# A fused eight-layer kernel: the recurrent layer's key-query products on four row groups, its value products in column groups, its head norm without a division, and its update of x on GpSimd

## The chip, the cores and the metric

The kernel runs as one program on one core of a Trainium2 chip. The metric is the device time of one execution in microseconds, as a median of several; lower is better. Below, "us" is microseconds. The engines are TensorE (PE in the profile), VectorE (DVE), ScalarE (ACT), GpSimd (POOL) and SyncE (SP).

## What is computed

Eight residual layers act on x (8 batches of 128 tokens by 128 features, fp32): attention, mixture of experts, attention, quantised feed-forward, **recurrent layer**, mixture of experts, attention, ternary feed-forward. Only the fifth is touched. For each batch, with q the normalised x, k and v the context, and 8 heads of 16 features:

```python
log_f_cum = jnp.cumsum(jax.nn.log_sigmoid(fg), axis=-1)
log_fg_mat = log_f_cum[:, :, :, None] - log_f_cum[:, :, None, :]
log_D = jnp.where(ltr, log_fg_mat + ig[:, :, None, :], -jnp.inf)
max_log_D = jnp.max(log_D, axis=-1, keepdims=True)
D = jnp.exp(log_D - max_log_D)
qk = jnp.einsum('bhsd,bhtd->bhst', qh, kh) / jnp.sqrt(jnp.float32(dh))
C = qk * D
normalizer = jnp.maximum(jnp.abs(jnp.sum(C, axis=-1, keepdims=True)), jnp.exp(-max_log_D))
h = jnp.einsum('bhst,bhtd->bhsd', C / (normalizer + EPS_BACKEND), vh)
mean = jnp.mean(h, axis=-1, keepdims=True)
var = jnp.var(h, axis=-1, keepdims=True)
h_norm = (h - mean) / jnp.sqrt(var + EPS_NORM)
h_norm = h_norm * norm_w.reshape(nh, dh)[None, :, None, :]
...
x = x + _L2_xattn_ref(_layernorm(x, axis=-1), ctx_1024, ctx_1024, L2_xattn_igate_w, L2_xattn_igate_b, L2_xattn_fgate_w, L2_xattn_fgate_b, L2_xattn_norm_w)
```

## The kernel before

A tile is one batch: 128 tokens on the partitions, 128 features across. There are eight tiles. Every engine has its own hand-written program; the order on an engine is the order of the code, and engines wait for each other by counted semaphores (`wait_ge`). The helper `tiles(eng, body, ..., lead=2)` writes out tiles 0 and 1, runs tiles 2 to 5 as a hardware loop of two turns with two tiles each, and writes out tiles 6 and 7.

The recurrent layer starts with the gates of all tiles (PE, then a chain of small DVE and ACT instructions on 64 partitions: sums, scans, splits into bf16 pieces). PE then turns `FA` (`L2097`, semaphore `tok_done`) so that ACT can write `a_tok` and `e_tok`. After that each tile passes these steps, for two sets of four heads (`st` is 0 or 1):

- PE `arg` (L2104, L2108, L2109): the exponent of the decay, three bf16 products of 512 columns per set. ACT `decay` (L898): four exponentials per set into `DD`.
- POOL `prep` (L593): q of the tile times a mask of four heads, 128x512, once per set, into `QM`. PE `qk` (L2118): keys (all 128 rows) times `QM`, one fp32 product of 512 columns per set. DVE `decayed` (L1304): product of both, from PSUM and `DD`, into `CC`.
- PE `pv` (L2128): four products of 128 columns per set whose weights are a slice of `VL`, 68 columns wide, in which only one head's values and a column of ones are not zero; they add up in one region of PSUM. ACT `oraw` (L906) copies it to `OL`, PE `back` (L2137) turns it to token-major in `MY`, 17 columns per head: 16 sums of values and the normaliser.
- DVE `heads`: `nrm` (L1316), `nrm2` (L1321), its reciprocal (L1325), values times it (L1329), sum (L1331), centred (L1333), squares and weighting by `norm_w` (L1335, L1336), sum of squares (L1339), `hve` (L1341, semaphore `hve_ready`). POOL `head_rstd` (L599): `hve` to the power -0.5.
- DVE `finish_head` (L1345) and `finish_add` (L1351): product with the result and update of x. They and the statistics for the next layer (L1358, L1362, memsets L1019) stand inside `heads` of the next tile. POOL `rstd_of` (L435, L436, L438) makes the next layer's mean and rstd of the tile before that.

At the layer's end the mixture of experts follows: DVE normalises tiles 0 to 3 (`norm_group`, L1058, four instructions), PE turns them (`moe_xt_group`, L1926) and makes the router scores (L1942) and gate and up products (L1960, L1961); DVE runs the router on them (L1575 to L1611), then `finish(Tile(7))`, two products with the gate (L1620), and `norm_group` for tiles 4 to 7 (L1058 again), for which PE waits with its next L1926.

## Time and profile before

| | |
|---|---|
| runs, median (lowest to highest) | 508.57 us (503.88 to 508.69), 3 runs |
| profiled execution, its own time | 499.63 us |
| its span, first to last instruction | 497.8 us |
| mean granted PE clock | 0.94 |
| busy: PE, DVE, ACT, POOL | 84%, 65%, 44%, 41% of the span |
| loop of the recurrent layer, per tile | 6.75 us |
| recurrent layer's tile steps | about 266 to 324 us of the span |

The profile comes from one execution, which was faster than the three that make up the median. Times in it are counted from the span's start. "Busy" is the union of an engine's instructions; the idle time before an instruction and what released it stand in brackets.

### The profile page before, as it was taken

The page shows a single profiled execution, that of the slowest core. Times are in us where ns is not written, and L with a number is a line of the kernel's source. Part 1 is how long each engine was busy: PE and PEld are TensorE (multiplying, and loading weights), DVE is VectorE, ACT ScalarE, POOL GpSimd, SP SyncE. Part 2 cuts the span into 40 slices and gives each one's busy share as a digit, 9 for nine tenths or more (in the row PEclk, how much of TensorE's full clock was granted, in tenths as well). Part 3 has the DMA queues.
Part 4 walks back from the last instruction along what each step waited for, and adds up shares of the span by engine and source line. Part 5 has one row for each costly group of instructions (what it writes and reads, how often), then busy time and mean ns, then how long its engine had stood idle before and what let it go on. Part 6 is the DMA issues. An engine that isn't in the chain of part 4 may idle for free. (4 is left out here: it accounts for less than half of the span.)

```text
span 497.8 us, 8838 instructions
## 1 busy us (share of the span) xinstructions
PE 416.5 (84%) x2733; PEld 245.5 (49%) x2738; DVE 321.3 (65%) x828; ACT 221.2 (44%) x464; POOL 203.1 (41%) x376
## 2 busy tenths in 40 slices
PE   6799988798999876757966978759999999986965
PEld 5355445455454453237963644525555645435342
DVE  4568863656878746699535688774235478866864
ACT  2355445533355432671323644244333345443666
POOL 3455552337455328052141377441427555533000
PEclk9999999899999998987997999875999999997987
DMA  7920000000000000000000000000000000000001
GB/s 181 228 66 2 0 1 2 0 0 2 1 2 1 0 2 1 1 0 1 0 1 0 2 0 1 1 1 0 1 0 1 1 1 2 0 1 1 0 1 43
DMA packets 16787, 6.87 MB, mean 14 GB/s; under 512 B 8025, under 2 KB 16622, under 8 KB 16750
## 3 DMA queue, kind: packets, MB, share of 16 engines
q1 hardware_dynamic: 16750, 6.41, 5.2%
q8 instruction: 19, 0.31, 0.3%
q14 instruction: 18, 0.15, 0.1%
HBM read 5.88 MB, written 0.52 MB: 13 GB/s over the span
## 5 line engine op out<-in xcount | busy, mean ns | idle before, releaser
L719 ACT ACTIVATE arena<-bank_skq 128x1024 f32<-128x1024 f32 x48 | 49.1, 1024 | 50.8 <-PE bank_skq L1812 50.8
L1487 DVE TENSOR_REDUCE q_tok_max<-bank_nat 128x8 f32<-128x1024 f32 x48 | 56.4, 1215 | 4.5 <-PE bank_nat L1789 4.5
L1812 PE MATMUL bank_skq<-arena 64*128 64x512 f32 x192 | 54.2, 641 | 0.2
L558 POOL TENSOR_TENSOR arena<-arena 128x512 f32<-128x512 f32 x24 | 32.2, 1343 | 52.6 <-DVE arena L1620 31.5
L1620 DVE TENSOR_TENSOR arena<-arena,bank_nat 128x512 f32<-128x512 f32 x24 | 16.3, 687 | 39.4 <-ACT arena L807 32.9
L807 ACT ACTIVATE arena<-bank_nat 128x512 f32<-128x512 f32 x28 | 16.7, 597 | 50.8 <-PE bank_nat L1961 50.8
L1960 PE MATMUL bank_nat<-xn_group_feat,w_gate 128*128 128x512 f32 x56 | 33.2, 678 | 0.0
L1961 PE MATMUL bank_nat<-xn_group_feat,w_up 128*128 128x512 f32 x56 | 31.8, 653 | 0.0
L490 POOL TENSOR_TENSOR arena<-k_feat,headmask 128x512 f32<-128x512 f32 x24 | 25.7, 1069 | 13.6 <-PE bank_nat L1789 10.7
L515 POOL COPY v_placed<-v_tok 128x64 f32<-128x64 f32 (+1 forms) x48 | 9.9, 242 | 49.1 <-PE bank L1827 39.8
L1827 PEld LDWEIGHTS bank<-arena,v_placed 128*32 128x32 f32 x768 | 19.6, 109 | 18.9 <-issue 16.6
L1789 PE MATMUL bank_nat<-arena,q_feat 32*128 32x512 f32 x192 | 28.3, 660 | 0.5 <-ACT q_feat L701 0.5
L1827 PE MATMUL bank<-arena,v_placed 128*32 128x128 f32 x768 | 25.9, 276 | 1.9 <-DVE x_res L1521 1.9
L898 ACT ACTIVATE arena<-bank_nat,a_tok 128x128 f32<-128x128 f32 x64 | 18.2, 368 | 19.1 <-PE bank_nat L2109 18.6
L435 POOL TENSOR_TENSOR var_eps<-mean_var,eps_col 128x1 f32<-128x1 f32 x32 | 6.1, 190 | 46.5 <-DVE mean_var L1031 34.2
L1502 DVE TENSOR_TENSOR arena<-bank,block_mask 128x1024 f32<-128x1024 f32 x16 | 19.6, 1222 | 8.5 <-PE bank L1800 7.8
L593 POOL TENSOR_TENSOR arena<-xn_group_feat,headmask 128x512 f32<-128x512 f32 x16 | 16.8, 1069 | 15.7 <-PE bank_nat L2118 11.9
L1685 PE MATMUL bank_nat<-ident 128*128 128x128 f32 x148 | 19.7, 296 | 2.3 <-POOL warm L424 2.3
L694 ACT ACTIVATE xn_feat<-bank 128x128 f32<-128x128 f32 x24 | 6.6, 277 | 33.6 <-PE bank L1773 33.6
L1685 PEld LDWEIGHTS bank_nat<-ident 128*128 128x128 f32 x148 | 19.0, 211 | 2.3 <-POOL warm L424 2.3
L438 POOL TENSOR_TENSOR rstd<-var_eps,minus_half 128x1 f32 (+1 forms) x32 | 18.3, 571 | 4.4 <-POOL mean L436 3.1
L1961 PEld LDWEIGHTS bank_nat<-xn_group_feat,w_up 128*128 128x128 f32 x56 | 11.9, 212 | 15.9 <-issue 15.9
(346 smaller groups left out, 976.5 us busy)
## 6 DMA issues: line engine op xcount, KB each, us to landing
x_res<-in_x_dram SPq DMA_DIRECT2D x2, 256.0 KB, 3.0
ctx_tok<-in_ctx_dram SPq DMA_DIRECT2D x2, 256.0 KB, 3.3
t_nat<-in_L_ffn_w_dram SPq DMA_DIRECT2D x2, 256.0 KB
w_gate<-in_L_ffn_Wg_dram SPq DMA_DIRECT2D x1, 512.0 KB, 4.2
w_up<-in_L_ffn_Wu_dram SPq DMA_DIRECT2D x1, 512.0 KB, 5.1
w_down<-in_L_ffn_Wd_dram SPq DMA_DIRECT2D x1, 512.0 KB, 4.2
w_gate<-in_L_ffn_w_gate_dram SPq DMA_DIRECT2D x1, 256.0 KB, 3.3
w_up<-in_L_ffn_w_up_dram SPq DMA_DIRECT2D x1, 256.0 KB, 3.6
```

The costliest lines, as they stand in the source:

```text
L438: g.tensor_tensor(T.at(rstd, off), vareps[:, k], halfc[:, :], ALU.pow).then_inc(rstd_ready, 1)
L490: g.tensor_tensor(KM[:, k], kt, hm4[:, :].unsqueeze(2).to_broadcast([P, 4, P]), ALU.mult).then_inc(S["km_ready"], 1)
L558: g.tensor_tensor(H[:, Q % 2, :], HU[:, r % 2, :], WB[:, r % 2, :], ALU.mult).then_inc(S["h_ready"], 1)
L719: s.activation(flat(PTs[:, k, r]), SKQ[:, :], ACT.Exp, scale=ATT_SCALE).then_inc(S["exp_done"], 1)
L1487: last = v.tensor_reduce(top, sc, AX.X, ALU.max)
L1502: v.tensor_tensor(QZ[:, :], qx, blk[:, :].unsqueeze(3).to_broadcast([P, 2, 4, P]), ALU.mult).then_inc(S["qz_ready"], 2)
L1685: mm(bank[:, 0:P], ident[:, :], ident[:, :], start=True, stop=True)
L1789: mm(B[i][:, :], QT[rows, k, :], KM[rows, k].rearrange("p j k -> p (j k)"), start=True, stop=True).then_inc(S["s_done"], 1)
L1812: mm(B[4 + i][:, :], KL[rows, k, r], QZ[rows, r].rearrange("p j q -> p (j q)"), start=True, stop=True).then_inc(S["skq_done"], 1)
L1827: last = mm(MY[32 * c:32 * c + 32, r * P:(r + 1) * P], VM[:, k, r, w:w + 32], PTs[:, k, r, 4 * i + c, :], start=(r == 0 and i == 0), stop= ...
L1960: mm(SC[Q % 2][:, :], Wg[m.m][:, c * P:(c + 1) * P], XT[:, gq, :], start=True, stop=True)
L1961: mm(PT[Q % 2][:, :], Wu[m.m][:, c * P:(c + 1) * P], XT[:, gq, :], start=True, stop=True).then_inc(S["gu_done"], 1)
```

## The change

- `qk`: a set of heads is no longer separated by masks over all 128 rows. `QM` keeps q under a mask of every second head (`pair`, 128x256, one POOL instruction for a tile instead of two of 128x512). PE multiplies 32 rows of the keys by 32 rows of `QM`, four products of 256 columns, each in a row group and a PSUM bank of its own.
- `pv`: weights are 32 columns wide (16 values, a one, zeros); each of eight products goes to a column group of its own, and none adds to another. `OL` and `back` are 128 partitions and 128 columns wide. The PSUM banks are dealt out anew: `arg` writes `OB` and `MK`, `qk` four banks, `pv` `MX`. `DD` and `CC` hold all 8 heads, in two buffers, so `decay` and `decayed` of a whole tile come together (same count and size of instructions).
- `heads`: the values aren't divided by the normaliser. Sum and centring act on the raw values from PSUM, and the epsilon of the variance is multiplied by the square of the normaliser (`nrm_sq`). The reciprocal and the division fall away, one instruction of 128x8 is added. It comes first in a tile's turn, ahead of `decayed`.
- POOL `head_update` takes over the product with the rstd and the update of x from DVE, with two waits on its own steps. The semaphore `hrs_ready` falls away.
- `FA` is turned as soon as it is written (`fa_ready`), and PE runs 20 and 12 idle products around it instead of 16 ahead of it. At the end `back(Tile(7))` stands ahead of `moe_xt_group`.

```diff
                         apart(k)
-                    for st in range(2):
-                        qt = T.at(XT[:, :, :].rearrange("p g (t d) -> p (g t) d", d=P), off).unsqueeze(1).to_broadcast([P, 4, P])
-                        g.tensor_tensor(QM[:, k, st], qt, hm8[:, 4 * st:4 * st + 4].unsqueeze(2).to_broadcast([P, 4, P]),
-                                        ALU.mult).then_inc(S["qm_ready"], 1)
-                def head_rstd(T, off=0):
+                    qt = T.at(XT[:, :, :].rearrange("p g (t d) -> p (g t) d", d=P), off).unsqueeze(1).to_broadcast([P, 2, P])
+                    g.tensor_tensor(QM[:, k], qt, pair[:, :].unsqueeze(2).to_broadcast([P, 2, P]),
+                                    ALU.mult).then_inc(S["qm_ready"], 1)
+                def head_update(T, off=0):
                     n = T.t + off
                     pool.wait_ge(S["hve_ready"], C + n + 1)
-                    g.tensor_tensor(hrs[:, :], hve[:, :], half8[:, :], ALU.pow).then_inc(S["hrs_ready"], 1)
+                    steps.mark(g.tensor_tensor(hrs[:, :], hve[:, :], half8[:, :], ALU.pow))
+                    steps.settle()
+                    steps.mark(g.tensor_tensor(hn[:, :].rearrange("p (h d) -> p h d", d=16),
+                                               hw[:, :].rearrange("p (h d) -> p h d", d=16),
+                                               hrs[:, :].unsqueeze(2).to_broadcast([P, 8, 16]), ALU.mult))
+                    steps.settle()
+                    x = T.at(X, off)
+                    g.tensor_tensor(x, x, hn[:, :], ALU.add).then_inc(x_new, 1)
...
                 prep(Tile(0))
-                tiles(pool, body, steps, 4, lead=2)
+                tiles(pool, body, steps, 8, lead=2)
                 rstd_of(5, Tile(6))
-                head_rstd(Tile(7))
...
-                steps.mark(v.tensor_tensor(FA[64:P, :], FC[r, :], MC[r, :], ALU.add))
+                v.tensor_tensor(FA[64:P, :], FC[r, :], MC[r, :], ALU.add).then_inc(S["fa_ready"], 1)
...
                     n, m = T.t + off, T.t + off - 1
-                    o = MY[:, 0:136].rearrange("p (h d) -> p h d", d=17)
+                    o = MY[:, 0:2 * P].rearrange("p (h x) -> p h x", x=32)
                     b16 = lambda ap: ap[:, :].unsqueeze(2).to_broadcast([P, 8, 16])
-                    if before:
-                        finish_head(T, off - 1)
                     dve.wait_ge(S["backl_done"], C + n + 1)
                     steps.mark(v.tensor_reduce(nrm[:, :], o[:, :, 16:17], AX.X, ALU.max, apply_absolute_value=True))
-                    steps.settle()
-                    if before:
-                        finish_add(T, off - 1)
+                    steps.mark(v.tensor_reduce(hs[:, :], o[:, :, 0:16], AX.X, ALU.add))
+                    steps.settle()
                     steps.mark(v.scalar_tensor_tensor(nrm2[:, :], nrm[:, :], 1e-6, T.at(etok_eps, off), ALU.add, ALU.max))
-                    steps.settle()
+                    steps.mark(v.scalar_tensor_tensor(hc[:, :, :], b16(hs), -1 / 16, o[:, :, 0:16], ALU.mult, ALU.add))
+                    steps.settle()
+                    steps.mark(v.tensor_tensor(hq[:, :, :], hc[:, :, :], hc[:, :, :], ALU.mult))
+                    steps.mark(v.scalar_tensor_tensor(nrm_sq[:, :], nrm2[:, :], LN_EPS, nrm2[:, :], ALU.mult, ALU.mult))
                     if before:
                         finish_stats(T, off - 1)
-                    steps.mark(v.reciprocal(nri[:, :], nrm2[:, :]))
-                    steps.settle()
+                    steps.settle()
+                    steps.mark(v.tensor_reduce(hv[:, :], hq[:, :, :], AX.X, ALU.add))
+                    steps.mark(v.tensor_tensor(hw[:, :], hc[:, :, :].rearrange("p h d -> p (h d)"), nw[:, :], ALU.mult))
                     if before:
                         finish_mean(T, off - 1)
-                    steps.mark(v.tensor_tensor(hb[:, :, :], o[:, :, 0:16], b16(nri), ALU.mult))
-                    steps.settle()
-                    steps.mark(v.tensor_reduce(hs[:, :], hb[:, :, :], AX.X, ALU.add))
-                    steps.settle()
-                    steps.mark(v.scalar_tensor_tensor(hc[:, :, :], b16(hs), -1 / 16, hb[:, :, :], ALU.mult, ALU.add))
-                    steps.settle()
-                    steps.mark(v.tensor_tensor(hq[:, :, :], hc[:, :, :], hc[:, :, :], ALU.mult))
-                    steps.mark(v.tensor_tensor(hw[:, :], hc[:, :, :].rearrange("p h d -> p (h d)"), nw[:, :], ALU.mult))
-                    steps.settle()
-                    dve.wait_ge(S["hrs_ready"], C + n)
-                    steps.mark(v.tensor_reduce(hv[:, :], hq[:, :, :], AX.X, ALU.add))
-                    steps.settle()
-                    v.tensor_scalar(hve[:, :], hv[:, :], 1 / 16, LN_EPS, ALU.mult, ALU.add).then_inc(S["hve_ready"], 1)
...
-                    for st in range(2):
-                        u = 2 * T.t + st
-                        if not (T.last and st == 1):
-                            decayed(u + 1, (st + 1) % 2)
-                        if st == 0 and T.last:
-                            next_norm()
-                        if st == 0 and not T.first:
-                            heads(T, -1, before=T.has_two_before)
+                    if T.last:
+                        next_norm()
+                    if not T.first:
+                        heads(T, -1, before=T.has_two_before)
+                    if not T.last:
+                        decayed(T, 0, 1)
...
-                keep_warm(SC[0], 16)
+                keep_warm(SC[0], 20)
+                pe.wait_ge(S["fa_ready"], C + 1)
+                tr(MX[:, 2 * P:3 * P], FA[:, :], ident[:, :]).then_inc(S["tok_done"], 1)
+                keep_warm(SC[0], 12)
                 pe.wait_ge(S["nm_ready"], C + 1)
-                tr(MX[:, 2 * P:3 * P], FA[:, :], ident[:, :]).then_inc(S["tok_done"], 1)
                 pe.wait_ge(consts, 10)
                 pe.wait_ge(rec_const, 2)
...
-                def qk(T, u, st, off=0):
+                def qk(T, off=0):
                     n, k = T.t + off, (T.k + off) % 2
-                    if st == 0:
-                        pe.wait_ge(S["ctk_ready"], C + n + 1)
-                    pe.wait_ge(S["qm_ready"], C + u + 1)
-                    pe.wait_ge(S["cc_ready"], C + u - 1)
-                    mm(PT[st][:, :], CTk[:, k, :], QM[:, k, st].rearrange("p j s -> p (j s)"), start=True,
-                       stop=True).then_inc(S["qk_done"], 1)
-                def pv(T, u, st, off=0):
-                    n, k = T.t + off, (T.k + off) % 2
-                    if st == 0:
-                        pe.wait_ge(S["ol_evac"], C + n)
-                        pe.wait_ge(S["vl_ready"], C + n + 1)
-                    pe.wait_ge(S["cc_ready"], C + u + 1)
-                    for j in range(4):
-                        last = mm(OB[0:68, st * P:(st + 1) * P], VL[:, k, st, 68 * j:68 * j + 68], CC[:, st, j, :],
-                                  start=(j == 0), stop=(j == 3))
-                    last.then_inc(S["pvl_done"], 1)
+                    pe.wait_ge(S["ctk_ready"], C + n + 1)
+                    pe.wait_ge(S["qm_ready"], C + n + 1)
+                    for st in range(2):
+                        pe.wait_ge(S["cc_ready"], C + 2 * n + st - 1)
+                        for i in (2 * st, 2 * st + 1):
+                            rows = slice(32 * i, 32 * i + 32)
+                            last = mm(B[i][:, 0:2 * P], CTk[rows, k, :], QM[rows, k].rearrange("p g s -> p (g s)"), start=True,
+                                      stop=True)
+                        last.then_inc(S["qk_done"], 1)
+                def pv(T):
+                    n, k = T.t, T.k
+                    pe.wait_ge(S["ol_evac"], C + n)
+                    pe.wait_ge(S["vl_ready"], C + n + 1)
+                    for st in range(2):
+                        pe.wait_ge(S["cc_ready"], C + 2 * n + st + 1)
+                        for c in range(4):
+                            h = 4 * st + c
+                            last = mm(MX[32 * c:32 * c + 32, st * P:(st + 1) * P], VL[:, k, h, :], CC[:, k, h, :],
+                                      start=True, stop=True)
+                        last.then_inc(S["pvl_done"], 1)
...
                 def body(T):
-                    for st in range(2):
-                        u = 2 * T.t + st
-                        if not (T.last and st == 1):
-                            arg(T, u + 1, (st + 1) % 2, (st + 1) // 2)
-                            qk(T, u + 1, (st + 1) % 2, (st + 1) // 2)
-                        if st == 0 and not T.first:
-                            back(T, -1)
-                        pv(T, u, st)
-                arg(Tile(0), 0, 0)
-                qk(Tile(0), 0, 0)
+                    if not T.last:
+                        arg(T, 0, 1)
+                        arg(T, 1, 1)
+                    if not T.first:
+                        back(T, -1)
+                    if not T.last:
+                        qk(T, 1)
+                    pv(T)
+                arg(Tile(0), 0)
                 pe.wait_ge(S["nm_ready"], C + 2)
+                arg(Tile(0), 1)
+                qk(Tile(0))
                 tiles(pe, body, lead=2)
+                back(Tile(7))
                 moe_xt_group(moes[1], 0)
```

How the order moves, at three places. On DVE in the tiles written out behind the loop, from the end of one tile's `decayed` on, before:

```order
L1345 TENSOR_TENSOR h_normed<-h_weighted,h_rstd 128x128
L1316 TENSOR_REDUCE normalizer<-bank 128x8
L1351 TENSOR_TENSOR x_res<-x_res,h_normed 128x128
L1321 SCALAR_TENSOR_TENSOR normalizer_eps<-normalizer,e_tok_eps 128x8
L1019 MEMSET spare 128x1
L1358 BN_STATS bn_stat<-x_res 128x6
L1325 RECIPROCAL normalizer_inv<-normalizer_eps 128x8
```

and in the changed kernel:

```order
L1327 TENSOR_REDUCE normalizer<-bank 128x8
L1328 TENSOR_REDUCE h_sum<-bank 128x8
L1330 SCALAR_TENSOR_TENSOR normalizer_eps<-normalizer,e_tok_eps 128x8
L1331 SCALAR_TENSOR_TENSOR h_centred<-h_sum,bank 128x128
L1333 TENSOR_TENSOR h_squares<-h_centred 128x128
L1334 SCALAR_TENSOR_TENSOR normalizer_sq_eps<-normalizer_eps 128x8
L1026 MEMSET spare 128x1
L1350 BN_STATS bn_stat<-x_res 128x6
L1338 TENSOR_REDUCE h_var_sum<-h_squares 128x8
```

The product with the rstd and the update of x have left DVE; the statistics of x (BN_STATS) now stand behind the squares and wait for GpSimd's update. On POOL at the same place, tile 6 and on, before:

```order
L593 TENSOR_TENSOR arena<-xn_group_feat,headmask 128x512 x2
L435 TENSOR_TENSOR var_eps<-mean_var,eps_col 128x1
L436 COPY mean<-mean_var 128x1
L438 TENSOR_TENSOR rstd<-var_eps,minus_half 128x1
L599 TENSOR_TENSOR h_rstd<-h_var_eps,minus_half 128x8
```

and in the changed kernel:

```order
L592 TENSOR_TENSOR arena<-xn_group_feat,head_in_pair 128x256
L435 TENSOR_TENSOR var_eps<-mean_var,eps_col 128x1
L436 COPY mean<-mean_var 128x1
L438 TENSOR_TENSOR rstd<-var_eps,minus_half 128x1
L599 TENSOR_TENSOR h_rstd<-h_var_eps,minus_half 128x8
L601 TENSOR_TENSOR h_normed<-h_weighted,h_rstd 128x128
L606 TENSOR_TENSOR x_res<-x_res,h_normed 128x128
```

Two instructions of 128x128 are new behind the power, and x is complete only after them. On PE where the layer ends, before:

```order
L2128 MATMUL bank_skq<-arena,v_placed_l 68x128 x8
L1926 MATMUL bank<-ident,xn_all 128x128 x4
L2137 MATMUL bank<-ident,ol_raw 128x68 x2
L1942 MATMUL bank_skq<-w_router,xn_group_feat 128x16 x4
L1960 MATMUL bank_nat<-xn_group_feat,w_gate 128x512
```

and in the changed kernel:

```order
L2126 MATMUL bank<-arena,v_placed_l 32x128 x8
L2135 MATMUL bank<-ident,ol_raw 128x128 x2
L1915 MATMUL bank<-ident,xn_all 128x128 x4
L1931 MATMUL bank_skq<-w_router,xn_group_feat 128x16 x4
L1949 MATMUL bank_nat<-xn_group_feat,w_gate 128x512
```

The last tile's turn to token-major (`ol_raw`) is now ahead of the turn of the experts' first group.

## Rows read from the trace of the kernel before

**Rows 1.** Stretches: us, length, busy (instructions) of PE, PEld, DVE, ACT, POOL; granted clock

```profile
286.56:293.31 6.75, 5.50 (x27) 3.19 (x28) 5.68 (x18) 2.84 (x12) 4.89 (x7) 1.00 0.00 0
264.00:266.00 2.00, 0.48 (x1) 0.36 (x3) 2.00 (x5) 0.02 (x1) 0.00 (x0) 0.52 0.00 0
88.00:92.00 4.00, 2.03 (x13) 0.92 (x12) 2.99 (x11) 2.19 (x4) 0.83 (x1) 1.00 0.00 0
```

**Rows 2.** Timeline of DVE, one tile of the loop: start, length, instruction, [idle before]

```profile
286.56 0.17 DVE L1341 TENSOR_SCALAR h_var_eps<-h_var_sum 128x8 f32<-128x8 f32 x1
286.81 1.29 DVE L1304 SCALAR_TENSOR_TENSOR arena<-bank_nat,arena 128x512 f32<-128x512 f32 x2
...
288.49 0.29 DVE L1345 TENSOR_TENSOR h_normed<-h_weighted,h_rstd 128x128 f32<-128x128 f32 x1 [0.39 <-POOL h_rstd L599]
...
289.00 0.82 DVE L1351 TENSOR_TENSOR x_res<-x_res,h_normed 128x128 f32 x1
...
289.75 1.00 DVE L1321 SCALAR_TENSOR_TENSOR normalizer_eps<-normalizer,e_tok_eps 128x8 f32<-128x8 f32 x1
...
292.46 0.29 DVE L1335 TENSOR_TENSOR h_squares<-h_centred 128x128 f32<-128x128 f32 x1
...
293.31 0.17 DVE L1341 TENSOR_SCALAR h_var_eps<-h_var_sum 128x8 f32<-128x8 f32 x1
```

**Rows 3.** Timeline of POOL in the same tile

```profile
286.81 1.65 POOL L599 TENSOR_TENSOR h_rstd<-h_var_eps,minus_half 128x8 f32<-128x8 f32 x1 [0.72 <-DVE h_var_eps L1341]
...
288.57 2.16 POOL L593 TENSOR_TENSOR arena<-xn_group_feat,headmask 128x512 f32<-128x512 f32 x2
...
291.69 0.19 POOL L435 TENSOR_TENSOR var_eps<-mean_var,eps_col 128x1 f32<-128x1 f32 x1 [0.96 <-DVE mean_var L1362]
...
292.17 0.67 POOL L438 TENSOR_TENSOR rstd<-var_eps,minus_half 128x1 f32 x1 [0.17 <-POOL mean L436]
```

**Rows 4.** Timeline of PE and ACT in the same stretch

```profile
285.57 1.14 ACT L898 ACTIVATE arena<-bank_nat,a_tok 128x128 f32<-128x128 f32 x4 [0.29 <-PE bank_nat L2109]
...
287.56 1.09 PE L2128 MATMUL bank_skq<-arena,v_placed_l 128*68 128x128 f32 x8 [0.37 <-DVE arena L1304]
...
289.74 1.12 PE L2118 MATMUL bank_nat<-arena,ctx_key 128*128 128x512 f32 x2 [0.43 <-POOL arena L593]
```

**Rows 5.** Groups of POOL instructions by line and shape: count, busy us, mean ns

```profile
L500 POOL TENSOR_TENSOR arena<-k_feat,group_side 128x256 f32<-128x256 f32 x24 | 14.7, 612 | 0.7 <-PE bank_skq L1812 0.4
L521 POOL TENSOR_TENSOR x_res<-x_res,b_out 128x128 f32<-128x128 f32 x8 | 3.6, 456 | 0.0
```

**Rows 6.** Timeline of PE in the first attention layer: row groups, then column groups

```profile
62.96 1.14 PE L1789 MATMUL bank_nat<-arena,q_feat 32*128 32x512 f32 x8
...
65.51 0.75 PE L1827 MATMUL bank<-arena,v_placed 128*32 128x128 f32 x20
```

**Rows 7.** Timeline of the layer's start

```profile
262.31 0.28 DVE L1278 TENSOR_TENSOR arena<-arena 64x128 f32<-64x128 f32 x1
...
265.47 0.48 PE L2097 MATMUL bank<-ident,arena 128*128 128x128 f32 x1 [4.35 <-DVE nm_third_by_head L1297]
...
279.70 0.17 DVE L1341 TENSOR_SCALAR h_var_eps<-h_var_sum 128x8 f32<-128x8 f32 x1
```

**Rows 8.** Timeline of the layer's end and the start of the experts

```profile
318.80 0.17 DVE L1341 TENSOR_SCALAR h_var_eps<-h_var_sum 128x8 f32<-128x8 f32 x1
...
323.94 0.22 DVE L1575 TENSOR_REDUCE r_max<-bank_skq 128x4 f32<-128x64 f32 x1
...
328.03 0.20 DVE L1611 CAST w_split<-w_rest 128x64 bf16<-128x64 f32 x1
...
330.43 3.17 DVE L1058 TENSOR_SCALAR xn_all<-x_res,mean,rstd 128x128 f32<-128x128 f32 x4
330.52 2.48 POOL L558 TENSOR_TENSOR arena<-arena 128x512 f32<-128x512 f32 x2 [0.20 <-DVE arena L1620]
...
333.65 1.12 PE L1926 MATMUL bank<-ident,xn_all 128*128 128x128 f32 x4 [2.75 <-DVE xn_all L1058]
```

105 lines of the change are left out of this document (52 added, 53 removed).

## The prediction

> **What bounds the kernel now.** I read three views: the table of stretches, to see how full each engine is in the recurrent layer; the timelines of DVE, POOL and PE over one tile of its loop, to see who waits for whom; and the timeline of the layer's two ends, since the loop's gain has to come out there.
>
> The page says that PE is busy for 84% of the span, and half of the change works on PE. In the loop that is misleading. One tile takes 6.75 us, with PE busy 5.50, DVE 5.68, POOL 4.89 and ACT 2.84 [rows 1]; none is full. DVE's timeline shows the ring. `hve` of a tile is done at 286.73 (286.56 + 0.17). Two `decayed` follow, 1.29, then DVE waits 0.39 for POOL's power L599. Then come L1345, the update of x L1351, which takes 0.82, and L1321, an instruction of 128x8, which takes 1.00. The next `hve` is done at 293.48, 6.75 later [rows 2]. Nothing in this ring waits for PE: PE waits for DVE before the value products (0.37) and for POOL's masked q before L2118 (0.43) [rows 4]. L1351 and L1321 are slow because of a neighbour: POOL's two L593 run from 288.57 to 290.73 [rows 3], L1321 ends at 290.75, and L1351 ends at 289.82, just behind the first L593, which ends at about half of the 2.16. Beside its 0.29 for a size of 128x128 (as L1345), L1351 loses 0.53, and L1321 with 0.17 for its size (as L1341) loses 0.83.
>
> At the layer's end the chain stays on DVE: `hve` of tile 6 at 318.97, the router from 323.94 to 328.23, then L1058 from 330.43 to 333.60, for which PE waits 2.75 with L1926 [rows 8]. From there PE's own work sets the time, so every microsecond by which L1058 comes earlier should stay to the end.
>
> **PE's part, at no price and no gain in the loop.** A tile has two L2118 of 1.12 each (two records each) and two groups of L2128 of 1.09 [rows 4], 4.4 in all. In the shape of the change, four products of 512 columns in row groups (eight records) take 1.14, half of it for 256 columns, 0.57; 20 records in column groups take 0.75, so 16 take 0.60 [rows 6]. The turns are as many as now, some 0.1 longer. So PE saves about 3.2 and keeps between 2.3 (5.50 less 3.2) and 3.0 a tile, if the tails of its groups no longer overlap. Since the ring doesn't run through PE, this alone is worth nothing. If the groups did not overlap at all, PE would have about 4.5, still under the 5.4 below. ACT keeps its two sets of 1.14 [rows 4], with copies about 3.
>
> **DVE's part.** L1345 (0.29), L1351 (0.82), the reciprocal, the division and one settled step leave it, and the wait of 0.39 too. What is left of `heads` is eight steps of about 0.32 (0.29 and a gap, as L1335 [rows 2]) less one or two that overlap, 2.5, and two `decayed`, 1.3: 3.8 a tile. That would be the period if nothing else came.
>
> **POOL's part is the new ring.** DVE's statistics of a tile now wait until POOL has made x, and POOL's order is: masked q, rstd of the tile before, power, product, update. Starting at the moment at which x of a tile is complete:
>
> 1. POOL: the spacer and the masked q, 0.19 + 0.61 (128x256 as L500 [rows 5]), done at 0.85. DVE beside it: statistics 0.1 to 0.39, sum of squares to 0.71; the weighting has two inputs in SBUF, as L1321 and L1351 had when they were held, and comes at 0.85 to 1.14; BN_AGGR is done at 1.3, `hve` at 1.5.
> 2. POOL: rstd, from L435 to the end of L438, 292.84 less 291.69 = 1.15 [rows 3], with 0.1 to notice the semaphore: 2.55.
> 3. The power L599, 1.65 [rows 3]: 4.2. `hve` has been waiting for it since 1.5.
> 4. A wait on its own step, 0.17 as before L438 [rows 3]; the product. No row has 128x128 with a broadcast; half of L500's 0.61 is 0.31, the whole update L521 is 0.46 [rows 5]. I take 0.38, as this one too has two inputs but one of them small: 4.75.
> 5. 0.17 again and the update, 0.46 as L521, the same instruction on x [rows 5]: 5.4.
>
> So the period goes from 6.75 to **5.4 us**, and POOL is the bound. The ends: 5.1 if the masked q holds nobody and the product costs 0.31; about 6.0 if every wait of POOL on itself is as long as the 0.39 that DVE had.
>
> What is late next: nothing on DVE (3.8), PE (up to 3.0) or ACT (3). `back` of a tile is behind two `arg` on PE and needs only `oraw`, so it is ready before DVE gets there.
>
> **The Trainium skill on the port.** The two held instructions ended with L593 [rows 2, 3]. "SBUF — State Buffer", section "Who interferes with whom", says that a DVE instruction with two SBUF inputs and a GpSimd one that reads SBUF exclude each other for the whole length of whichever came first. On L593 the trace agrees. L1335, squares of an SBUF tile, ran 0.29 from 292.46 inside the power L438, 292.17 to 292.84 [rows 2, 3]: here the row disagrees, and the row decides. By the rule the result would be the first rival below.
>
> **The start.** Until the first maxima are spread by head, at about 265.4, DVE's chain is the same. Then PE has stood still for 4.35 us ahead of L2097, and works at half clock (0.52 in 264 to 266) [rows 1, 7]. The change fills that gap with `FA` (ready at 262.59 [rows 7]) and 12 idle products, so PE goes on at full clock from about 265.8 (the last idle product ends a little after the wait). The first `arg` is done at 266.5; two tiles of ACT's work, 2.9 each, bring `oraw` of tile 0 at 272.3; `back` and `heads` without statistics (0.5 and 2.1) give `hve` of tile 0 at **275.0 instead of 279.87** [rows 7]. x of tile 0 follows 2.9 later (0.1, 1.65, 0.17, 0.38, 0.17, 0.46), `hve` of tile 1 1.5 after that, at **279.5 instead of 286.73**.
>
> **The sum.** `hve` of tile 6 comes five periods later, 279.5 + 27.0 = 306.5 instead of 318.97 [rows 8]: 12.4 earlier. Then x of tile 6 is complete 3.9 later and `hve` of tile 7 1.3 after that, 5.2, where the router began after 4.97: 0.2 is given back. The turn of the experts' first group is now behind `back` of tile 7, but that and ACT's copy and router scores are done some 3.5 us after `hve` of tile 6, under the 5.2. The router takes its 4.3, during which POOL makes x of tile 7 (x of tile 6 at 3.9, then rstd, power, product and update, 5.2 from there: 9.1, the router ends at 9.5). Then statistics, two L1620, L1058 beside L558 as now [rows 8]. Saved: **12.2 us**. Against the profiled execution's 499.63 that is 487.4. That execution lay 9 us under the median of 508.57, whose runs span 4.8; I take the same difference from the median: 508.57 - 12.2 = **496.4 us**. What this kernel's measurement can tell from no change is about 1%, 5 us.
>
> **Rivals.**
>
> *The port lock holds throughout.* The power then keeps DVE's small two-input steps (normaliser, later the squares) until 4.2, they hold POOL's product and update by turns, and each tile gains 0.3 to 0.9 us: period 5.7 to 6.3. Five periods and the start give 7.5 to 10.5 us saved, 498 to 501. For: L1321 and L1351. Against: L1335. Chance 0.17.
>
> *POOL is no bound.* If DVE's statistics and the chain on POOL overlap better than I wrote down (the masked q has been made earlier, the product is cheap, the power starts before the rstd's end), the period falls towards DVE's 3.8, say 4.4: 5 more saved, 491.5. Against: the order on POOL is fixed, rstd ahead of the power. Chance 0.13.
>
> *PE falls to half clock.* With 2.3 to 3.0 of 5.4 it is busy 43 to 55%. A stretch with 2.03 of 4.00 us kept clock 1.00 [rows 1], but that was a short one. At half clock PE needs 5.6 to 6.0 a tile, it becomes the bound with its waits for `decayed` at some 6.4, and six tiles lose 1.0 each: 6 saved, 502.5. Since it would then be nearly always busy, the clock should come back in between. Chance 0.15.
>
> *Slower: DVE and POOL take strict turns.* Place: the loop. If every POOL instruction, the power of 1.65 included, excludes nearly all of DVE's, a tile takes the sum of both, 3.8 + 4.8 = 8.6 us (POOL: 0.8, 1.15, 1.65, 0.38, 0.46, waits 0.34). Six periods are 51.6 instead of 39.1, less 4.9 at the start: 7.6 slower, 516. It would decide from a period of about 7.6. Against: DVE's `decayed` ran its 1.29 beside L599 [rows 2, 3]. Chance 0.04.
>
> *The change doesn't do what it says:* the groups on PE don't overlap; worked out above, it moves nothing.
>
> **Numbers.** The forecast, with a period of 5.1 to 6.0, has 0.51 and spans 493 to 500. The range takes in the lock and most of the clock case and of the faster case: 489 to 503.5. Faster by over 1% (under 503.5): 0.51 + 0.17 + 0.13 + 0.09 of the clock case = 0.90. Within 1%: 0.06. Slower: 0.04.
>
> **What would show it.** In the changed profile: `hve` (now L1343) every 5.4 us; POOL without idle time in the loop but for short waits, the chain L435, L438, L599, L601, L606 back to back; DVE waiting for POOL's L606 ahead of its statistics by 1 us or more; PE busy about half, waiting for `hve`; clock 1.00 from 264 on. The forecast is wrong if L601 or L606 takes over 0.6, if DVE's two-input steps lie at the length of the power, if clock is 0.50 in the loop, or if L1065 for tiles 4 to 7 comes less than 10 us earlier.

## The result, and the profile after

| | before | changed |
|---|---|---|
| median of four runs each, side by side | 506.23 us (502.85 to 508.69) | 484.16 us (481.33 to 488.12) |
| a second comparison, 17 and 6 runs | 504.42 us (499.29 to 508.14) | 483.30 us (481.77 to 487.06) |
| profiled execution: own time, span, granted clock | 499.63, 497.8, 0.94 | 486.46, 484.7, 0.91 |

The changed kernel is faster: ratio 0.957 [0.947, 0.968], in the second comparison 0.960 [0.954, 0.966], which is 20.3 us (17.4 to 23.3). The prediction said 496.4 (489.0 to 503.5), 12.2 us saved. The sign was right; the size was not, and the time lies below the range, and below the 491.5 of the fastest rival.

The page of the changed kernel first: PE has lost 10.5 us of busy time, DVE 15.5, and the shares (84 and 65% before) have hardly moved, so they tell nothing of where the time went.

```profile
span 484.7 us, 8935 instructions
PE 406.0 (84%) x2802; PEld 240.7 (50%) x2802; DVE 305.8 (63%) x805; ACT 219.8 (45%) x464; POOL 197.5 (41%) x384
```

POOL's timeline over one good tile of the loop, with DVE's `hve` between, answers to [rows 3]. This is the ring that was foretold: masked q (0.61 instead of 2.16), rstd, power, product, update.

```profile
285.71 0.16 DVE L1334 SCALAR_TENSOR_TENSOR normalizer_sq_eps<-normalizer_eps 128x8 f32<-128x8 f32 x1
286.66 0.17 DVE L1343 SCALAR_TENSOR_TENSOR h_var_eps<-h_var_sum,normalizer_sq_eps 128x8 f32<-128x8 f32 x1
286.81 0.19 POOL L435 TENSOR_TENSOR var_eps<-mean_var,eps_col 128x1 f32<-128x1 f32 x1 [1.81 <-DVE mean_var L1354]
...
287.82 1.65 POOL L599 TENSOR_TENSOR h_rstd<-h_var_eps,minus_half 128x8 f32<-128x8 f32 x1
289.54 0.40 POOL L601 TENSOR_TENSOR h_normed<-h_weighted,h_rstd 128x128 f32<-128x128 f32 x1
290.14 0.45 POOL L606 TENSOR_TENSOR x_res<-x_res,h_normed 128x128 f32 x1 [0.19 <-POOL h_normed L601]
...
290.69 0.61 POOL L592 TENSOR_TENSOR arena<-xn_group_feat,head_in_pair 128x256 f32<-128x256 f32 x1
291.68 0.17 DVE L1343 SCALAR_TENSOR_TENSOR h_var_eps<-h_var_sum,normalizer_sq_eps 128x8 f32<-128x8 f32 x1
291.83 0.19 POOL L435 TENSOR_TENSOR var_eps<-mean_var,eps_col 128x1 f32<-128x1 f32 x1 [0.53 <-DVE mean_var L1354]
```

From `hve` to `hve` (L1343, 286.66 to 291.68) it takes 5.02 us. But L435 waits 1.81 in one turn and 0.53 in the next: the loop isn't even. Its six intervals are 4.03, 6.30, 5.02, 7.17, 4.81 and 4.71. PE's timeline shows why; it answers to [rows 4].

```profile
277.03 0.38 PE L2135 MATMUL bank<-ident,ol_raw 128*128 128x128 f32 x2
280.08 0.80 PE L2113 MATMUL bank_nat<-arena,ctx_key 32*128 32x256 f32 x8 [2.67 <-POOL arena L592]
280.81 1.08 PE L2126 MATMUL bank<-arena,v_placed_l 128*32 128x128 f32 x16
281.83 0.61 PE L2096 MATMUL bank_skq<-causal,identb 128*128 128x512 bf16 x1
...
285.11 0.71 PE L2113 MATMUL bank_nat<-arena,ctx_key 32*128 32x256 f32 x8 [0.54 <-issue]
285.75 0.64 PE L2126 MATMUL bank<-arena,v_placed_l 128*32 128x128 f32 x16
286.33 0.39 PE L2096 MATMUL bank_skq<-causal,identb 128*128 128x512 bf16 x1
```

The key products wait 2.67 us for POOL's masked q, which now stands behind `head_update` on POOL. PE has nothing to do meanwhile. Then the same instructions take longer: the value products 1.08 instead of 0.64, `arg` 0.61 instead of 0.39. The table of stretches has the clock, as in [rows 1]: 1.00 while PE stands still, 0.50 afterwards.

```profile
278.00:280.00 2.00, 0.00 (x0) 0.00 (x0) 1.51 (x7) 1.34 (x6) 1.82 (x5) 1.00 0.01 4
282.00:284.00 2.00, 2.00 (x6) 0.67 (x5) 0.27 (x1) 0.88 (x3) 1.73 (x3) 0.50 0.00 0
294.00:296.00 2.00, 2.00 (x6) 0.82 (x5) 0.04 (x1) 0.92 (x4) 1.73 (x5) 0.50 0.00 0
```

At the layer's end DVE's group of four now runs ahead of POOL's L558 and takes 1.11 instead of 3.17, and PE's L1915 no longer waits for it, where it waited 2.75 [rows 8]. Of these 2.06 us 1.1 are gained: the group starts 0.94 later behind `hve` of tile 7 (7.51 instead of 6.57), as DVE waits 1.12 for ACT ahead of the last product with the gate (L1609).

```profile
320.49 1.11 DVE L1065 TENSOR_SCALAR xn_all<-x_res,mean,rstd 128x128 f32<-128x128 f32 x4
321.37 2.59 POOL L558 TENSOR_TENSOR arena<-arena 128x512 f32<-128x512 f32 x2 [2.18 <-ACT arena L823]
321.77 1.11 PE L1915 MATMUL bank<-ident,xn_all 128*128 128x128 f32 x4
```

So that every kernel below can be compared, I cut each profile at six events: the first instruction that spreads the maxima by head (DVE, 264.13 before), `hve` of tile 0, of tile 6, of tile 7, the end of the second group of `xn_all`, and the first `x_largest` of the feed-forward layer behind the experts. "Saved" is the sum of all five parts against before's 184.1; the last column is the timed ratio, in microseconds of the runs of before beside it. `warm_to_end` isn't in the table, as its profile is of an execution slower than its others.

| kernel | start | six tiles | tile 7 | end | experts | saved in the profile | saved by the times (95%) |
|---|---|---|---|---|---|---|---|
| before | 15.7 | 39.1 | 5.1 | 9.6 | 114.6 | | |
| forecast | 10.9 | 31.5 | 5.2 | 9.6 | 114.6 | 12.2 | |
| changed | 10.3 | 32.0 | 4.6 | 8.5 | 112.3 | 16.4 | 20.3 (17.4 to 23.3) |
| start_only | 13.0 | 39.1 | 5.1 | 8.5 | 114.6 | 3.8 | 4.7 (2.6 to 6.9) |
| pe_part | 11.0 | 32.9 | 5.1 | 9.4 | 112.8 | 12.9 | 16.2 (13.3 to 19.2) |
| pe_part_mask | 11.0 | 39.3 | 5.1 | 8.5 | 110.6 | 9.6 | 9.4 (6.6 to 12.2) |
| pe_as_before | 13.2 | 38.6 | 4.6 | 8.2 | 112.3 | 7.2 | 9.1 (6.6 to 11.5) |
| update_dve | 10.3 | 30.9 | 5.1 | 9.4 | 112.0 | 16.4 | 19.9 (16.6 to 23.2) |
| division_kept | 11.0 | 35.6 | 4.6 | 8.0 | 109.6 | 15.3 | 17.8 (15.2 to 20.5) |
| q_one_ahead | 10.3 | 28.5 | 4.6 | 8.5 | 112.8 | 19.4 | 21.0 (18.4 to 23.7) |
| q_one_ahead_warm | 10.3 | 29.5 | 4.6 | 8.1 | 109.6 | 22.0 | 22.2 (19.4 to 25.0) |

The parts repeat to 0.3 us in a second profile of before and to 0.1 in one of the changed kernel. What lies ahead of the first event does not: it took 264.1 and 269.2 us in the two profiles of before and 262.9 to 269.1 in those of the other kernels in the table, with the same code but for the idle products, which begin just before that event.

### The profile page after: what moved, and what is told of

It reads as the page before. It is cut to its first block, busy times and chain, and to the rows that moved or that the text cites. A ratio compares the mean times of both kernels' runs of the same rounds, so it can differ in the third digit from the quotient of the medians.

```text
span 484.7 us, 8935 instructions
## 1 busy us (share of the span) xinstructions
PE 406.0 (84%) x2802; PEld 240.7 (50%) x2802; DVE 305.8 (63%) x805; ACT 219.8 (45%) x464; POOL 197.5 (41%) x384
## 4 chain that ended last, share of the span: by engine, by line
PE 60%; DVE 18%; ACT 7%; issue 7%; POOL 5%; SPq 1%; DMA 1%; POOLq 0%; DVEq 0%; ACTq 0%
PE bank_skq L1801 10%; PE bank_nat L1949 5%; PE bank L1816 5%; PE bank_nat L1950 5%; PE bank_nat L1778 4%; PE bank_skq L1973 3%; PE bank L2011 3%; PE bank L1973 2%; PE bank L1767 2%; PE bank L1836 2%; POOL h_rstd L599 2%; PE bank_skq L1962 2%; PE bank L1825 2%; DVE xn_all L1065 1%; PE bank L1762 1%
## 5 line engine op out<-in xcount | busy, mean ns | idle before, releaser
L558 POOL TENSOR_TENSOR arena<-arena 128x512 f32<-128x512 f32 x24 | 32.2, 1347 | 50.0 <-DVE arena L1609 30.6
L1609 DVE TENSOR_TENSOR arena<-arena,bank_nat 128x512 f32<-128x512 f32 x24 | 16.4, 687 | 38.6 <-ACT arena L815 37.4
L490 POOL TENSOR_TENSOR arena<-k_feat,headmask 128x512 f32<-128x512 f32 x24 | 25.8, 1073 | 13.6 <-PE bank_nat L1778 12.5
L1950 PE MATMUL bank_nat<-xn_group_feat,w_up 128*128 128x512 f32 x56 | 30.6, 628 | 0.0
L1816 PEld LDWEIGHTS bank<-arena,v_placed 128*32 128x32 f32 x768 | 19.6, 109 | 18.9 <-issue 16.6
L1674 PE MATMUL bank_nat<-ident 128*128 128x128 f32 x180 | 24.8, 302 | 2.2 <-POOL warm L424 2.2
L1674 PEld LDWEIGHTS bank_nat<-ident 128*128 128x128 f32 x180 | 24.0, 217 | 2.2 <-POOL warm L424 2.2
L435 POOL TENSOR_TENSOR var_eps<-mean_var,eps_col 128x1 f32<-128x1 f32 x32 | 6.1, 192 | 44.1 <-DVE mean_var L1038 34.1
L907 ACT ACTIVATE arena<-bank_skq,a_tok 128x128 f32<-128x128 f32 x64 | 17.7, 381 | 5.8 <-PE bank_skq L2101 2.9
L1950 PEld LDWEIGHTS bank_nat<-xn_group_feat,w_up 128*128 128x128 f32 x56 | 12.1, 215 | 16.2 <-issue 16.2
L438 POOL TENSOR_TENSOR rstd<-var_eps,minus_half 128x1 f32 (+1 forms) x32 | 17.8, 558 | 4.0 <-POOL mean L436 2.7
L1500 DVE RECIPROCAL rden<-bank 128x16 f32<-128x16 f32 x24 | 6.2, 258 | 20.0 <-PE bank L1825 19.7
```

Source lines behind the costliest of these rows:

```text
L490: g.tensor_tensor(KM[:, k], kt, hm4[:, :].unsqueeze(2).to_broadcast([P, 4, P]), ALU.mult).then_inc(S["km_ready"], 1)
L558: g.tensor_tensor(H[:, Q % 2, :], HU[:, r % 2, :], WB[:, r % 2, :], ALU.mult).then_inc(S["h_ready"], 1)
L1674: mm(bank[:, 0:P], ident[:, :], ident[:, :], start=True, stop=True)
L1816: last = mm(MY[32 * c:32 * c + 32, r * P:(r + 1) * P], VM[:, k, r, w:w + 32], PTs[:, k, r, 4 * i + c, :], start=(r == 0 and i == 0), stop= ...
L1950: mm(PT[Q % 2][:, :], Wu[m.m][:, c * P:(c + 1) * P], XT[:, gq, :], start=True, stop=True).then_inc(S["gu_done"], 1)
```

## The experiments

**Both kernels once more.** `before_again` and `after_again` are the two kernels unchanged.

> The kernel before, unchanged, against itself. Theory A (the profiled execution of before was a lucky one: 499.63 where the runs lie at 503 to 509, with a granted clock of 0.94; ordinary executions lose 5 to 9 us in stretches at half clock, outside the recurrent layer as well as in it): the new profile shows a mean clock of 0.90 to 0.92, a time of 503 to 509, and the loop of the recurrent layer still at 6.75 us a tile. Theory B (the recurrent layer of before is itself slower in ordinary executions, and the change gains the whole 22 us there): the layer, from the first spread maxima to the normalised second group of the experts, takes clearly more than the 69.5 us of the first profile. Ratio 1.00 in both.

> The changed kernel, unchanged, for a second profile and a narrower interval. If the true gain is the 12 to 14 us that the two profiles show, the ratio is 0.972 to 0.976; if it is the 22 us of the first comparison, 0.957. In the profile: h_var_eps every 4.6 to 5.0 us where the clock is full and every 6.3 to 7.2 where PE fell to half clock in the wait for the masked q.

`before_again` had a ratio of 0.997 [0.992, 1.001], so a difference of 1% can be told, and 0.5% hardly. Its median is 500.56, that of the runs of before beside it 504.42. These 27 executions of one kernel lie between 499.3 and 508.1 us, those under 501 at a granted clock of 0.93 to 0.94, those over 505 at 0.90 to 0.91. The profile of `before_again` has a span of 504.5 us at 0.906, where the first had 497.8 at 0.94, but its recurrent layer takes 69.7 us and the loop 6.75 a tile again, so theory B is refuted. Theory A holds only in part: seven of its ten executions lie under 502, so the first profile was no rare case. The stretch of the first 100 us, which the change doesn't touch, shows it, here in the first profile and then in the second:

```profile
0.00:100.00 100.00, 84.75 (x613) 47.27 (x613) 61.31 (x192) 45.67 (x93) 42.68 (x106) 0.98 0.24 60
```

```profile
0.00:100.00 100.00, 83.81 (x609) 46.82 (x610) 58.67 (x181) 44.92 (x93) 41.64 (x105) 0.91 0.24 60
```

The Trainium skill, "TensorE: Matmul & The Clock Gate", section "Part 1: The HAM clock gate", says that how many products run at the lower clock differs from one run of a kernel to the next; these two stretches (0.98 and 0.91 for the same code) agree.

The ratio of `after_again`, 0.960, is nearer to the 0.957 of the first comparison than to the 0.972 to 0.976 of the two profiles, and its six intervals are those of the first profile to 0.01 us.

**PE's part alone.** `pe_part` has the new products, their order, the small masked q and the new layer ends; the division and the update of x stay on DVE as before. It undoes this of the changed kernel (core of it):

```diff
-                def head_update(T, off=0):
+                def head_rstd(T, off=0):
...
-                    steps.mark(g.tensor_tensor(hrs[:, :], hve[:, :], half8[:, :], ALU.pow))
-                    steps.settle()
...
+                    g.tensor_tensor(hrs[:, :], hve[:, :], half8[:, :], ALU.pow).then_inc(S["hrs_ready"], 1)
...
+                    steps.mark(v.reciprocal(nri[:, :], nrm2[:, :]))
...
+                    steps.mark(v.tensor_tensor(hb[:, :, :], o[:, :, 0:16], b16(nri), ALU.mult))
```

> The PE part alone: row groups, column groups, banks, the order of a tile and the two ends as in the changed kernel; the head norm divides by the normaliser and DVE makes the product with the rstd and the update of x, as before. My theory (the loop was bound by a ring through DVE and POOL, which PE isn't part of): most of the loop's gain is gone but for the port waits of the two large masks (0.5 to 1 us a tile), so about 6 us a tile, and 8 to 10 us of the gain are left with the start: 0.98. Rival (PE's work bounded the loop): 0.96 to 0.97, as the whole change.

Measured: 487.56 us, ratio 0.968 [0.962, 0.974], 16 of the 20 us. The loop runs at 5.46 to 5.54 a tile. The prediction had called this part worth nothing there; the theory above missed too (about 6 us a tile and 0.98), and the time fell where its rival, PE's shorter work, had put it. The time alone can't tell the two theories apart; the profile and the next run do. Timeline of POOL and DVE over the place of [rows 2, 3]:

```profile
283.35 0.69 POOL L593 TENSOR_TENSOR arena<-xn_group_feat,head_in_pair 128x256 f32<-128x256 f32 x1
283.79 0.40 DVE L1356 TENSOR_TENSOR x_res<-x_res,h_normed 128x128 f32 x1
284.11 0.15 DVE L1326 SCALAR_TENSOR_TENSOR normalizer_eps<-normalizer,e_tok_eps 128x8 f32<-128x8 f32 x1
```

The update takes 0.40 instead of 0.82, the normaliser 0.15 instead of 1.00. That is 1.27 of the 1.28 us between 6.75 and 5.47. The masked q is 0.69 long instead of 2.16 and over before DVE gets to the normaliser.

**The same with the large mask.** If that is the cause, POOL writing two masks of 128x512 must bring it back though PE keeps its short products. `pe_part_mask` is `pe_part` with:

```diff
-                    g.tensor_tensor(QM[:, k], qt, pair[:, :].unsqueeze(2).to_broadcast([P, 2, P]),
-                                    ALU.mult).then_inc(S["qm_ready"], 1)
...
+                    for half in range(2):
+                        last = g.tensor_tensor([QM2, QM][half][:, k], qt, pair[:, :].unsqueeze(2).to_broadcast([P, 4, P]), ALU.mult)
+                    last.then_inc(S["qm_ready"], 1)
```

> The PE part alone (division and update of x on DVE), but GpSimd makes the masked q in two products of 128x512 a tile, as before; the first is not used, and half of the second is. Theory: the loop of the PE part runs at 5.48 us a tile instead of 6.75 because DVE's update of x and its normaliser step no longer wait at the port for two large products of GpSimd, 0.53 and 0.83; with the large products the loop returns to 6.6 to 6.8 a tile, 7 to 8 us more than the PE part, ratio about 0.983. Rival (PE's shorter work gave the loop's gain): the loop stays at 5.5.

Measured: 494.78 us, 0.981 [0.976, 0.987]; the tiles are back at 6.74 and 6.90. Timeline of a tile of 6.74:

```profile
293.44 2.16 POOL L595 TENSOR_TENSOR arena<-xn_group_feat,head_in_pair 128x512 f32<-128x512 f32 x2
293.88 0.82 DVE L1359 TENSOR_TENSOR x_res<-x_res,h_normed 128x128 f32 x1
294.62 1.00 DVE L1329 SCALAR_TENSOR_TENSOR normalizer_eps<-normalizer,e_tok_eps 128x8 f32<-128x8 f32 x1
```

These are the 0.82 and 1.00 of [rows 2], to the hundredth, with PE's short products. In the tiles of 6.90 the update alone takes 1.06, and the normaliser's maximum comes 0.75 later, since it waits for PE. So the loop's gain in `pe_part` comes from POOL's shorter instruction: without it, the shorter products gain nothing. That is shown for the loop; the mask's other price, PE waiting for it, has the same sign. The reverse is not shown: no run has the short mask with the old products, with which PE is busy 5.50 us of a tile [rows 1], more than the 5.47 that `pe_part` takes, so the shorter products may well be needed to reach it. "SBUF — State Buffer", section "Who interferes with whom", in the Trainium skill says that a DVE instruction with two SBUF inputs and a GpSimd one that reads SBUF exclude each other for the whole length of the first; L1329, which ends 0.02 after L595, agrees.

**PE's part undone.** `pe_as_before` is the changed kernel with products, masks and columns as before (the value products of it):

```diff
-                            last = mm(MX[32 * c:32 * c + 32, st * P:(st + 1) * P], VL[:, k, h, :], CC[:, k, h, :],
-                                      start=True, stop=True)
+                            last = mm(MX[0:68, st * P:(st + 1) * P], VL[:, k, st, 68 * c:68 * c + 68], CC[:, k, h, :],
+                                      start=(c == 0), stop=(c == 3))
```

> The changed kernel with the key and value products, their masks and tile shapes as before (masked q of four heads in two products of 128x512 on GpSimd, 68 columns of weights a head), and the rest as changed: no division, update of x on GpSimd, two sets of heads together, both ends. Theory: GpSimd's ring grows by 1.5 us of masks to about 6.2 to 6.5 a tile and PE has 4.3 to 4.7 of work after it; the time is within 3 us of before minus the start's 5: ratio 0.98 to 0.99. Rival (DVE's shorter work is what gained): 0.965 to 0.97.

Measured: 496.21 us, 0.982 [0.977, 0.987], 9 of 20 us; 6.9 to 7.05 in four of the six tiles, where 6.2 to 6.5 were expected. With the division gone and the update on POOL, the loop is no shorter than before. The wait has moved to the next instructions with two SBUF inputs:

```profile
287.15 2.08 POOL L593 TENSOR_TENSOR arena<-xn_group_feat,headmask 128x512 f32<-128x512 f32 x2
287.38 0.96 DVE L1334 TENSOR_TENSOR h_squares<-h_centred 128x128 f32<-128x128 f32 x1
288.26 1.00 DVE L1335 SCALAR_TENSOR_TENSOR normalizer_sq_eps<-normalizer_eps 128x8 f32<-128x8 f32 x1
```

**Update on DVE.** `update_dve` is the changed kernel, product and update back on DVE (`finish_head`, `finish_add`), the division still gone.

```diff
-                def head_update(T, off=0):
+                def head_rstd(T, off=0):
...
+                    steps.mark(v.tensor_tensor(hn[:, :].rearrange("p (h d) -> p h d", d=16),
...
+                    v.tensor_tensor(x, x, hn[:, :], ALU.add).then_inc(x_new, 1)
```

> The changed kernel with the product and the update of x back on DVE; GpSimd makes only the power. My theory (POOL is the new bound at 5.0 a tile): DVE's ring is hve, power 1.65, product, update, statistics and the rest, 0.1 + 1.65 + 0.1 + 0.3 + first steps 0.5 + 0.3 + statistics to hve 1.5 = 4.4 to 4.7, so the same or 2 us faster than the changed kernel. Rival (moving the update to GpSimd is what gained): 3 to 6 us slower than the changed kernel.

Measured: 483.61 us, 0.961 [0.954, 0.967], not told apart from the changed kernel. The loop takes 5.28 a tile, not the 4.4 to 4.7 expected. DVE now waits for the power:

```profile
286.85 0.29 DVE L1344 TENSOR_TENSOR h_normed<-h_weighted,h_rstd 128x128 f32<-128x128 f32 x1 [1.27 <-POOL h_rstd L598]
...
287.56 0.29 DVE L1350 TENSOR_TENSOR x_res<-x_res,h_normed 128x128 f32 x1
```

x is complete at 287.85, 1.03 after the power's end (286.82); on POOL it was 1.12 after it (289.47 to 290.59). The path is about as long either way, and the time that the move frees on DVE isn't wanted there. The sums are equal in the profile (16.4), but not the parts: the six tiles are 1.1 shorter with the update on DVE, where the masked q no longer stands behind it, and tile 7 and the end are 1.4 longer.

**The start alone.** `start_only` is the kernel before with `fa_ready` and the idle products:

```diff
-                keep_warm(SC[0], 16)
+                keep_warm(SC[0], 20)
+                pe.wait_ge(S["fa_ready"], C + 1)
+                tr(MX[:, 2 * P:3 * P], FA[:, :], ident[:, :]).then_inc(S["tok_done"], 1)
+                keep_warm(SC[0], 12)
                 pe.wait_ge(S["nm_ready"], C + 1)
-                tr(MX[:, 2 * P:3 * P], FA[:, :], ident[:, :]).then_inc(S["tok_done"], 1)
```

> The kernel before with the start of the change alone: FA is turned as soon as it is written, with 20 and 12 idle products on PE. Theory: the first products run at full clock; from the first spread maxima to the first h_var_eps it takes 13.5 to 14.5 us instead of 15.7, the loop stays at 6.75, and the time falls by 1 to 2 us, ratio 0.996 to 0.998. Rival (the start's whole 5.5 us comes from this): 10.3 us to the first h_var_eps, ratio 0.989.

Measured: 501.60 us, 0.991 [0.986, 0.995]: 4.7 us, at the edge of what can be told, of which the profile has 2.7 at the start and 1.1 at the end. That is more than expected (13.0 us to the first `hve` instead of 13.5 to 14.5); the rival, with 10.3, is refuted. The clock in the stretch from 264 to 272 is 1.00. The other 2.7 of the changed kernel's start (10.3 against 13.0) come with the rest of the change: `pe_as_before`, which has the idle products and the old forms, has 13.2, and `pe_part` and `division_kept`, with the new forms and the division, have 11.0, so 0.7 of it goes with the division.

The 1.1 at the end were gained with the old order there. DVE's group of four took 3.17 beside POOL's L558 in before and 2.12 here; in `update_dve`, which has the new order, it took 3.05 and nothing was gained:

```profile
332.73 2.12 DVE L1058 TENSOR_SCALAR xn_all<-x_res,mean,rstd 128x128 f32<-128x128 f32 x4
```

```profile
316.88 3.05 DVE L1057 TENSOR_SCALAR xn_all<-x_res,mean,rstd 128x128 f32<-128x128 f32 x4
317.11 2.48 POOL L558 TENSOR_TENSOR arena<-arena 128x512 f32<-128x512 f32 x2 [0.33 <-ACT arena L815]
```

So the length of this group goes with when L558 starts, 0.09 and 0.23 us after it in before and `update_dve`, 0.53 in `start_only` and 0.88 in the changed kernel. The new order of the layer's end is neither needed for the gain nor enough for it.

**The division alone.** `division_kept` is the changed kernel with reciprocal and division in `heads`, and sum and centring behind them, one step after the other:

```diff
+                    steps.mark(v.reciprocal(nri[:, :], nrm2[:, :]))
+                    steps.settle()
+                    steps.mark(v.tensor_tensor(hb[:, :, :], o[:, :, 0:16], b16(nri), ALU.mult))
```

> The changed kernel with the division by the normaliser kept (reciprocal, product, sum and centring on the divided values, one step after the other), the update still on GpSimd. Theory: in the loop the longer DVE chain lies ahead of the wait for GpSimd's x, so it costs only where DVE has no slack: the six intervals grow by 0 to 4 us, ratio 0.960 to 0.968. Rival (the division is what gained over the PE part): the full 0.6 to 0.9 us in each of eight tiles, ratio 0.970 or more.

Measured: 487.53 us, 0.965 [0.959, 0.970]; the changed kernel has 0.960 [0.954, 0.966] in another comparison, so the division's price, 2.5 us by the two ratios, isn't settled by the times. The profile has 4.3 more in start and loop (0.7 and 3.5) and 2.7 less in the experts; the 3.5 lie within the 0 to 4 expected.

**The masked q ahead of the update.** In `q_one_ahead` POOL makes it two tiles ahead, so PE no longer waits for `head_update`. `q_one_ahead_warm` adds six idle products a tile, and `warm_to_end` has five and 11 more ahead of the last `back`.

```diff
-                    if not T.last:
-                        prep(T, 1)
+                    if T.has(2):
+                        prep(T, 2)
```

```diff
+                    if T.has(-2):
+                        pe.wait_ge(S["ol_evac"], C + T.t)
+                        for _ in range(6):
+                            mm(MX[:, 3 * P:4 * P], ident[:, :], ident[:, :], start=True, stop=True)
```

> The changed kernel, with GpSimd making the masked q two tiles ahead instead of one, so that it no longer stands behind the update of x for which it need not wait. Theory: PE's stand of 2.7 us a tile ahead of the key products, and the half clock that follows it, come from this order; without them POOL's ring of about 4.7 to 5.0 us a tile is left, the six intervals of h_var_eps add up to 28 to 30 us instead of 32.0, and the time falls by 2 to 4 us against the changed kernel. Rival: PE then waits as long for the head norm, falls to half clock all the same, and nothing changes.

> The same, with six idle products of 128 columns (1.4 us a tile) on PE ahead of the turn to token-major. Theory: the clock stays at 1.00 through the layer and the six intervals are 28 to 29 us. If the clock was full without them, they cost nothing or some tenths; if they delay the turn, each tile loses up to 1.4 us and the six intervals reach 34.

> Masked q two tiles ahead, five idle products a tile, and eleven more ahead of the last tile's turn to token-major, where PE stands for 3.0 us and falls to half clock for the experts' first products. Theory: clock 1.00 until the experts, their first products take half as long but lie beside DVE's router, so only what PE bounds after it gains: 0 to 2 us against the kernel with six idle products a tile, ratio 0.950 to 0.956. Rival: the clock falls later instead, in the wait for the second group, and nothing is gained.

Measured: 482.91 (0.958 [0.953, 0.964]), 481.25 (0.956 [0.951, 0.962]) and 484.14 us (0.956 [0.951, 0.962]). None is told apart from the changed kernel by its interval, so the 2 to 4 us expected of `q_one_ahead` aren't shown by the times; `q_one_ahead_warm` has the lowest median of all. The profiles show the loop. With q ahead it is even, 5.0 a tile behind a first interval of 4.03, and 28.5 for six instead of 32.0, as the theory had it:

```profile
282.04 0.17 DVE L1344 SCALAR_TENSOR_TENSOR h_var_eps<-h_var_sum,normalizer_sq_eps 128x8 f32<-128x8 f32 x1
283.15 1.51 PE L2114 MATMUL bank_nat<-arena,ctx_key 32*128 32x256 f32 x8 [0.45 <-DVE arena L1317]
284.59 1.08 PE L2127 MATMUL bank<-arena,v_placed_l 128*32 128x128 f32 x16
287.04 0.17 DVE L1344 SCALAR_TENSOR_TENSOR h_var_eps<-h_var_sum,normalizer_sq_eps 128x8 f32<-128x8 f32 x1
288.15 1.21 PE L2114 MATMUL bank_nat<-arena,ctx_key 32*128 32x256 f32 x8
```

PE still falls to the lower clock (1.08 for the value products, as above), but starts early enough that it costs nothing. Keeping it at the higher one (0.95 of full speed from 274 to 306) makes the loop no faster, 29.5. No run keeps the clock up and leaves the masked q behind the update, so how the two long turns of the changed kernel divide into wait and lower clock isn't separated.

The clock at which PE reaches the experts does count. The first 10 us after the second `xn_all` group, in before, in the changed kernel and in `q_one_ahead_warm`, have PE nearly as busy and clocks of 0.50, 0.67 and 1.00.

```profile
333.60:343.60 10.00, 9.28 (x27) 6.19 (x28) 3.84 (x23) 4.61 (x6) 0.47 (x1) 0.50 0.01 2
```

```profile
321.60:331.60 10.00, 8.85 (x29) 5.59 (x29) 4.41 (x23) 5.21 (x7) 3.62 (x3) 0.67 0.00 0
```

```profile
316.69:326.69 10.00, 8.85 (x42) 5.45 (x42) 5.20 (x26) 6.29 (x9) 4.27 (x4) 1.00 0.01 2
```

In the next 10 us it is 0.88, 0.99 and 1.00, and the experts take 114.6, 112.3 and 109.6 us. Time lost to the lower clock, 10 times what is missing to 1.00 in both stretches, is 6.2, 3.4 and 0: differences of 2.8 and 3.4 where the experts differ by 2.3 and 2.7. The other profiles fall in line: 0.50 and 0.87 with 114.6 us (`before_again`, `start_only`), 0.67 or 0.68 and then 0.98 to 1.00 with 112.0 to 112.8 (five more), 0.83 and 1.00 with 110.6 (`pe_part_mask`), 1.00 and 1.00 with 109.6 (`division_kept`). The last two have no idle products in the loop, so it isn't shown that those of `q_one_ahead_warm` are what brought PE there at 1.00.

## Why the prediction was wrong

The failed step is in the sum "Saved: 12.2 us", behind the loop. It held for the loop's end (`hve` of tile 6 relative to the first event: 12.5 earlier, foretold 12.4), by two errors that cancelled, and missed what follows: tile 7 was put at 0.2 given back and gained 0.5; "L1058 beside L558 as now" was put at no gain and gained 1.1; and "From there PE's own work sets the time" took that work to be as long as before, where it became 2.3 us shorter with PE at a higher clock. The sum gave these last two terms nothing, without a reason. The prediction's own sign of being wrong, a clock of 0.50 in the loop, came as well.

- **The start, forecast 4.9: 5.5.** Right in mechanism and nearly in size.
- **The loop, forecast 7.6 for six tiles: 7.1.** POOL's ring is what was described, and a step without disturbance takes 4.7 to 5.0, not 5.4: L435 starts 1.24 after x is complete instead of at 1.4, and what follows it runs with less between the instructions. Three of the terms: product 0.40 (forecast 0.38), update 0.45 (0.46), power 1.65. Against it stand two steps of 6.3 and 7.2. That nothing is late next on PE was wrong: PE's key products wait 2.67 for the masked q, which I had counted as 0.85 of POOL's ring without asking who waits for it. The rival "PE falls to half clock" then came true in part. Two errors cancelled.
- **"Since the ring doesn't run through PE, this alone is worth nothing."** Wrong, and this would have misled anyone who wanted to know which part to make. I had found the 0.53 and 0.83 that L593 costs DVE [rows 2, 3], and credited their end to moving the update. But PE's part shrinks L593, and does it alone (`pe_part`, `pe_part_mask`). The move to POOL, which I took for the heart of the change, is worth nothing measurable (`update_dve`). That holds for the order of the change: with the masked q two tiles ahead and the update on POOL the six tiles take 28.5, 2.4 less than in `update_dve`, and no run has that order with the update on DVE.
- **"If the groups did not overlap at all, PE would have about 4.5."** This sum is wrong. Eight records of 256 columns and 16 of 128 are as many columns as the old products have, so nothing would be saved and 5.5 would be left, over the 5.4 of POOL's ring. The old forms show it: PE is busy 5.1 to 5.4 us of a tile in `pe_as_before`. The groups did overlap, so it cost nothing.
- **Tile 7, forecast 0.2 given back: 0.5 gained.** It is the same ring, 4.6 instead of 5.2.
- **The end "as now": 1.1 gained.** L1065 no longer runs beside L558, 1.11 instead of 3.17. When L558 starts is a matter of timing: `start_only` gained 1.1 with the old order, `update_dve` nothing with the new one. Where a slow instruction owes its length to a neighbour, a shift of either is a term of its own.
- **The experts, forecast nothing: 2.3 gained,** with PE there at a higher clock, in line with the other profiles. The row for it was to be had: 0.50 in the first 10 us of the stage in before.
- **The baseline.** These add up to 16.4. I set the saving of one profile against a median of three runs, 508.57; over 17 runs the median is 504.4, so 2 to 4 us of the miss are that. And the range came from the terms of one profile, while executions of the same kernel lie 5 us apart.

16.4 is 1 us under the interval of the times, and 3.9 under its middle. The two pairs of profiles differ by 13.1 and 19.3 in span, on either side of it, and all of that scatter lies ahead of the recurrent layer and behind the experts, in code that is the same. Behind the experts no gain is seen: 49.4 to 51.8 us in all twelve profiles, on average 50.5 in the three with before's layer (`start_only` counted with them) and 50.6 in the other nine. Both profiled executions of the changed kernel, 486.46 and 487.06, lie above its medians of 484.16 and 483.30. So its usual execution is 2 to 4 us faster than the profiled ones, about what is missing; where, ahead of the layer or at a clock with which the experts take less than 112.3, stays open.

The rival of a port lock that includes the power is refuted. In the changed kernel DVE's squares, with two inputs in SBUF, take 0.29 inside the power (287.82 to 289.47), while beside the update L606 L1334 takes 0.42 instead of 0.16, to the end of L606:

```profile
278.77 0.49 POOL L606 TENSOR_TENSOR x_res<-x_res,h_normed 128x128 f32<-128x128 f32 x1
278.87 0.42 DVE L1334 SCALAR_TENSOR_TENSOR normalizer_sq_eps<-normalizer_eps 128x8 f32<-128x8 f32 x1
...
289.06 0.29 DVE L1333 TENSOR_TENSOR h_squares<-h_centred 128x128 f32<-128x128 f32 x1
```

## What to carry to other kernels

When an instruction is slow because of a neighbour on another engine, list every part of the change that shortens or moves the neighbour, not only the part that moves the instruction. When work is queued ahead of another item on an engine, ask who waits for that item, and what the waiting engine's clock will be afterwards. And read the granted clock of the stage behind the change: what a stage leaves to the next, here 2 to 5 us, is part of the sum. And before a saving read in one profile is set against a median, look how far that execution lies from the others of its kernel.

## What the runs showed of the hardware

- The power on GpSimd doesn't hold DVE's instructions with two SBUF inputs (0.29 for the squares inside it), while a product of 128x512 holds them to its end (0.82 and 1.00, 0.96 and 1.00).
- After 2.67 us without work PE's clock fell to 0.50 in its next products although it was then busy without a break (2.00 of 2.00 us).
- The same stage of the experts took 114.6, 112.3, 110.6 and 109.6 us with granted clocks of 0.50, 0.67, 0.83 and 1.00 in its first 10 us.
- DVE's group of four `xn_all` (128x128) took 3.17 us beside POOL's products of 128x512 and 1.11 ahead of them, and 2.12 when they started 0.53 us after it.
- Row groups and column groups do overlap: eight records of 32x256 take 0.71 us, and 16 with 32 columns of weights 0.64, at the higher clock; as many columns without groups take 1.93 and 1.91 (`pe_as_before`). The forecasts from [rows 6] were 0.57 and 0.60.
